# A transformer layer whose W2 is read a second time and split in 512-column pieces late in item 0's attention

### Which function is being tuned?

```python
h = layernorm(x, gamma1, beta1)
Q, K, V = heads(h @ Wq + bq), heads(h @ Wk + bk), heads(h @ Wv + bv)
attn = softmax(where(causal, Q @ K.T / sqrt(32), -inf))
x1 = x + (attn @ V) @ Wo + bo
h2 = layernorm(x1, gamma2, beta2)
ff = gelu(h2 @ W1 + b1, approximate=False) @ W2 + b2     # W1 512x2048, W2 2048x512
return x + g * (x1 + ff - x)
```

### What was edited?

W2 is loaded in two halves ahead of the attention steps, and only its squares and norm are made from that copy: two squares before the first step, two in steps 3 and 4, the norm in steps 5 and 6. Its halves are then read again in steps 10 and 31, each as eight DMAs of one 128x512 block, into the right half of `g_all`'s token columns, as 4 chunks of 128 float32. The splits are made of one block each: ScalarE's in steps 22 to 29 and 37 to 44, VectorE's one step later.

```diff
--- before.py
+++ after.py
@@ -155,10 +155,12 @@
 W1_SUMS = {1: (0, 2), 2: (0, 3), 3: (0, 0), 6: (0, 1), 7: (1, 2), 8: (1, 3), 9: (1, 0), 10: (1, 1)}
 W1_BIAS, STAT_1 = {0: range(0, 4), 1: range(4, 8), 2: range(8, 12), 3: range(12, 16)}, 4
 SPLIT_1 = {8: 2, 10: 3, 12: 0, 14: 1}
-W2_LOAD = {4: 1, 6: 0}
-SQUARE_2 = {10 + n: k for n, k in enumerate(QUARTERS)}
-STAT_2 = 14
-SPLIT_2 = {STAT_2 + 2 + n: k for n, k in enumerate(QUARTERS)}
+SQUARE_2 = {3: 0, 4: 1}
+STAT_2 = 5
+RELOAD_2 = {10: 1, 31: 0}
+W2_ROWS = [FJ // 2 * half + n for half in (1, 0) for n in range(FJ // 2)]
+HIGH_2 = {s: j for s, j in zip([*range(22, 30), *range(37, 45)], W2_ROWS)}
+LOW_2 = {s + 1: j for s, j in HIGH_2.items()}
 SQUARE_1 = {5: 2, 6: 3, 8: 0, 9: 1}
 _ORDER = [("ctx", TT - 1), ("h2", TT - 1)]
 
@@ -283,6 +285,7 @@
         w_in = [sem(f"w_in{m}") for m in range(4)]
         w1_in = [sem("w1_in0"), sem("w1_in1")]
         w2_in = [sem("w2_in0"), sem("w2_in1")]
+        w2_again = [sem("w2_again0"), sem("w2_again1")]
         biases_in, late_in = sem("biases_in"), sem("late_in")
         consts_made = sem("consts_made")
         squared = sem("squared")
@@ -319,6 +322,14 @@
         last_high, last_low = sem("last_high"), sem("last_low")
         f2_filled, out_ready, stored = sem("f2_filled"), sem("out_ready"), sem("stored")
 
+        def w2_late(j):
+
+            s, q = divmod(j % (FJ // 2), FJ // 4)
+            return g_all[:, s, DK * q:DK * (q + 1), T // 2:].bitcast(F32)
+
+        def row_chunks(w):
+            return w.rearrange("p (k c) -> p k c", k=DK)
+
         def hidden_bank(j):
 
             return trans_ps[1] if j == FJ - 1 else dense_ps[j % 2]
@@ -407,6 +418,19 @@
                     sp.dma_start(stacks[row:row + 1, 0, :, :, qt * P:(qt + 1) * P].rearrange("r j d t -> r (j d) t"),
                                  max_rows[NH * part:NH * (part + 1), :]).then_inc(guarded, 16)
 
+            def w2_load(half):
+
+                sp.wait_ge(low_split, SPLITS + DK // 2 * (2 - half))
+                rows = slice(FJ // 2 * half, FJ // 2 * (half + 1))
+                sp.dma_start(w2_stage[:, rows], w2_rows[:, rows]).then_inc(w2_in[half], 16)
+
+            def w2_reload(half):
+
+                sp.wait_ge(squared, SPLITS + 2 * DK)
+                sp.wait_ge(low_split, SPLITS + DK + FJ // 2 * (1 - half))
+                for j in range(FJ // 2 * half, FJ // 2 * (half + 1)):
+                    sp.dma_start(w2_late(j), row_chunks(w2_rows[:, j])).then_inc(w2_again[half], 16)
+
             def rows_out(i, t):
                 store_out(i - 1, t)
 
@@ -423,9 +447,13 @@
                 if i + 1 < B:
                     load_x(i + 1, 0)
                 guard_rows(i, 1)
+                if first:
+                    w2_load(1)
                 z_turn(i, 3)
                 if i + 1 < B:
                     load_x(i + 1, 1)
+                if first:
+                    w2_load(0)
                 for s in range(STEPS):
                     if s in GUARD_AT:
                         guard_rows(i, GUARD_AT[s])
@@ -433,13 +461,8 @@
                         rows_out(i, F_EVAC[s])
                     if s - 1 in ROW_AT and ROW_AT[s - 1] != ROW_JOBS[-1]:
                         row_turn(i, ROW_AT[s - 1])
-                    if first and s in W2_LOAD:
-                        half = W2_LOAD[s]
-                        sp.wait_ge(biased, 2)
-                        sp.wait_ge(low_split, SPLITS + DK // 2 * (2 - half))
-                        rows = slice(FJ // 2 * half, FJ // 2 * (half + 1))
-                        sp.dma_start(w2_stage[:, rows], w2_rows[:, rows]).then_inc(w2_in[half], 16)
-
+                    if first and s in RELOAD_2:
+                        w2_reload(RELOAD_2[s])
             def iteration(i):
                 stack_parts(i, 0)
                 if i > 1:
@@ -689,6 +712,8 @@
                     act.wait_ge(gelu_done, FJ * f + j + 1)
                     if j == 0:
                         act.wait_ge(stacked, 16 * STACK_DMAS * (f + 2))
+                        if f == 0:
+                            act.wait_ge(low_split, SPLITS + DK + FJ)
                     act.activation(g_hi[:, j], probs[:, j % 2], ACT.Copy, scale=scale[:, 4:5]).then_inc(g_high, 1)
 
             def exps(i, g, first):
@@ -701,6 +726,11 @@
                 act.activation(probs[:, g % 3, 0:width], trans_ps[g % 2][:, 0:width], ACT.Exp, bias=log_p,
                                scale=exp_scale).then_inc(exp_done, 1)
 
+            def square_2(k):
+                act.wait_ge(w2_in[k // 2], 16)
+                act.activation(w2_hi[:, 4 * k:4 * k + 4], w2_stage[:, 4 * k:4 * k + 4], ACT.Square,
+                               accum_out=sq_f[:, 1, k:k + 1]).then_inc(squared, 1)
+
             def split_high_1(k):
                 act.wait_ge(scaled, 3)
                 act.activation(w1_hi[:, k], w1_stage[:, k], ACT.Copy,
@@ -754,8 +784,6 @@
                     if 1 <= s <= NG:
                         probs_high(i, s - 1)
                     if s in UNIT_EVAC and i + 1 < B:
-                        if first:
-                            act.wait_ge(low_split, SPLITS + 2 * DK)
                         unit_high(i + 1, UNIT_EVAC[s])
                     if s in ROW_AT:
                         row_high(i, ROW_AT[s])
@@ -763,14 +791,12 @@
                         context_copy(i, *CTX_EVAC[s + 1])
                     if first:
                         if s in SQUARE_2:
-                            k = SQUARE_2[s]
-                            act.wait_ge(w2_in[k // 2], 16)
-                            act.activation(w2_hi[:, 4 * k:4 * k + 4], w2_stage[:, 4 * k:4 * k + 4], ACT.Square,
-                                           accum_out=sq_f[:, 1, k:k + 1]).then_inc(squared, 1)
-                        if s in SPLIT_2:
-                            k = SPLIT_2[s]
+                            square_2(SQUARE_2[s])
+                        if s in HIGH_2:
+                            j = HIGH_2[s]
                             act.wait_ge(scaled, 4)
-                            act.activation(w2_hi[:, 4 * k:4 * k + 4], w2_stage[:, 4 * k:4 * k + 4], ACT.Copy,
+                            act.wait_ge(w2_again[j // (FJ // 2)], 16 * FJ // 2)
+                            act.activation(row_chunks(w2_hi[:, j]), w2_late(j), ACT.Copy,
                                            scale=scale[:, 5:6]).then_inc(high_split, 1)
                 context_copy(i, TT - 1, VP - 1)
 
@@ -798,6 +824,8 @@
                     for k in QUARTERS[1:]:
                         split_high_1(k)
                 z_rows_high(0, t)
+            for k in QUARTERS[0:2]:
+                square_2(k)
             attention(0, True)
             for i in range(1, B):
                 project(i, False)
@@ -1382,11 +1410,10 @@
                     dve.reciprocal(cf, prod[:, 2:3]).then_inc(out_ready, 1)
                     dve.wait_ge(out_ready, 1)
                     dve.tensor_scalar(gates_f[:], gates[:], cf, None, ALU.mult).then_inc(scaled, 1)
-                if s in SPLIT_2:
-                    k = SPLIT_2[s]
-                    dve.wait_ge(high_split, SPLITS + DK + QUARTERS.index(k) + 1)
-                    rows = slice(4 * k, 4 * k + 4)
-                    dve.scalar_tensor_tensor(w2_lo[:, rows], w2_stage[:, rows], scale[:, 5:6], w2_hi[:, rows],
+                if s in LOW_2:
+                    j = LOW_2[s]
+                    dve.wait_ge(high_split, SPLITS + DK + W2_ROWS.index(j) + 1)
+                    dve.scalar_tensor_tensor(row_chunks(w2_lo[:, j]), w2_late(j), scale[:, 5:6], row_chunks(w2_hi[:, j]),
                                              ALU.mult, ALU.subtract).then_inc(low_split, 1)
 
             def attention(i, first):
```

### Where does the old version spend its time?

How to read it: one execution, slowest core, us unless ns; L and a number is a source line. 1 busy time by engine, 2 the same in 40 slices (tenths; PEclk the granted TensorE clock), 3 DMA queues, 4 the chain that set the end, 5 groups by cost and what they waited for, 6 DMA issues and landing times.

```text
span 2579.7 us, 49972 instructions
## 1 busy us (share of the span) xinstructions
PE 2505.6 (97%) x18390; PEld 1331.3 (52%) x18390; DVE 1876.3 (73%) x4914; ACT 1565.8 (61%) x2580; POOL 656.5 (25%) x1308
## 2 busy tenths in 40 slices
PE   7669999999999999999999999999999999999999
PEld 3334555545455554555555455554555545455565
DVE  7877868677676776868577776767767687786872
ACT  5574756657475664757567475665746566475661
POOL 2241322313122131322213132231322213132230
PEclk9579999999999999999999999999999999999999
DMA  6413141321313123131311313122132321314110
GB/s 203 112 20 76 39 95 30 79 50 47 87 38 87 38 55 74 35 90 42 83 34 47 87 38 87 38 71 58 46 80 46 78 42 46 79 38 95 25 43 17
DMA packets 310916, 159.52 MB, mean 62 GB/s; under 512 B 188304, under 2 KB 280464, under 8 KB 310160
## 3 DMA queue, kind: packets, MB, share of 16 engines
q1 hardware_dynamic: 308544, 155.28, 25.8%
q10 hardware_dynamic: 2128, 1.06, 0.2%
HBM read 46.69 MB, written 16.78 MB: 25 GB/s over the span
## 4 chain that ended last, share of the span: by engine, by line
PE 91%; DVE 4%; ACT 2%; issue 1%; DMA 1%; POOL 1%; ACTq 0%; DVEq 0%; POOLq 0%
PE dense L961 24%; PE dense L943 23%; PE score L882 18%; PE score L1013 5%; PE trans L832 5%; PE dense L981 5%; PE value L1032 3%; PE trans L981 2%; PE value L1034 2%; PE trans L943 2%; DVE pt_lo L1169 1%; DVE score L1306 1%; PE score L901 1%; PE trans L901 1%; PE trans L813 1%
## 5 line engine op out<-in xcount | busy, mean ns | idle before, releaser
L701 ACT ACTIVATE probs<-trans,small 128x512 f32<-128x512 f32 (+1 forms) x704 | 518.6, 739 | 299.5 <-PE trans L832 286.5
L961 PE MATMUL dense<-w_hi,g_all 128*128 128x512 f16 x2048 | 638.5, 379 | 0.0
L1169 DVE TENSOR_TENSOR pt_lo<-probs,pt_hi 128x512 f16<-128x512 f32 (+1 forms) x704 | 467.6, 665 | 206.2 <-PE value L1034 154.7
L534 POOL TENSOR_SCALAR_AFFINE_SELECT probs<-probs 128x128 f32<-128x128 f32 (+2 forms) x704 | 299.4, 426 | 1010.7 <-ACT probs L701 1008.9
L943 PE MATMUL dense<-h_all,w_hi 128*128 128x512 f16 x1800 | 535.6, 379 | 0.0
L1306 DVE CUSTOM_DVE_ANT_0 score<-score,mask_wide 128x512 f32<-128x512 f32 (+3 forms) x1024 | 483.0, 508 | 60.2 <-PE score L1013 59.3
L625 ACT ACTIVATE pt_hi<-probs 128x512 f16<-128x512 f32 (+1 forms) x704 | 409.3, 581 | 43.0 <-POOL probs L534 43.0
L961 PE MATMUL dense<-w_lo,g_all 128*128 128x512 f16 x1024 | 387.6, 379 | 0.0
L943 PE MATMUL dense<-h_all,w_lo 128*128 128x512 f16 x900 | 340.8, 379 | 0.0
L685 ACT ACTIVATE probs<-dense,b,small 128x512 f32<-128x512 f32 x225 | 174.9, 777 | 258.9 <-PE dense L943 258.8
L882 PE MATMUL score<-z_all,w_hi 128*128 128x512 f16 x960 | 286.3, 380 | 2.1 <-DVE rmax L1306 1.8
(11 more groups left out here) (189 smaller groups left out, 3495.5 us busy)
## 6 DMA issues: line engine op xcount, KB each, us to landing
stacks<-g_all SPq DMA_DIRECT2D x360, 128.0 KB, 2.4
xn<-in_x SPq DMA_DIRECT2D x64, 256.0 KB, 2.9
out<-att SPq DMA_DIRECT2D x64, 256.0 KB, 2.2
base<-in_x SPq DMA_DIRECT2D x60, 256.0 KB, 2.8
g_all<-in_L_cond_W SPq DMA_DIRECT2D x4, 2048.0 KB, 13.1
stacks<-w_hi SPq DMA_DIRECT2D x24, 128.0 KB, 2.3
stacks<-max_rows SPq DMA_DIRECT2D x128, 4.0 KB, 1.8
h_all<-row_parts SPq DMA_TRANSPOSE x96, 3.1
```

What stands on the lines that cost most here:

```text
L534: pool.affine_select(out=own, in_=own, compare_op=ALU.is_ge, fill=0.0, base=0, pattern=[[0, heads], [1, P]], channel_multiplier=-1).then_i ...
L701: act.activation(probs[:, g % 3, 0:width], trans_ps[g % 2][:, 0:width], ACT.Exp, bias=log_p, scale=exp_scale).then_inc(exp_done, 1)
L961: mm = pe.matmul(ff_bank(t)[:], gsrc[:, j, t * P:(t + 1) * P], wsrc[:, j], start=(n == 0), stop=(n == F_MMS - 1))
L1169: dve.tensor_tensor(pt_lo[:, g % 2, 0:width], probs[:, g % 3, 0:width], pt_hi[:, g % 3, 0:width], ALU.subtract).then_inc(p_low, 1)
```

### What were the times without the change?

| | us |
|---|---|
| measured, median of 3 runs | 2581.97 (2578.55 to 2582.35) |
| profiled execution, its own time | 2581.41 |
| profiled execution, span | 2579.7 |
| PE (TensorE) busy | 2505.6, 97% |
| DVE (VectorE) busy | 1876.3, 73% |
| ACT (ScalarE) busy | 1565.8, 61% |
| chain that ended last, PE's share | 91% |

### What did the forecast say?

In item 0's attention TensorE isn't the limit: ScalarE and VectorE end the waits to 155 us, all three share it after. Sum: -8.5 - 4 + 4 + 5 + 0.5, or -3 us, giving 2579 us, range 2571 to 2588.

### Did it help?

Run time stayed within half a per cent, up by 0.28%.

The changed kernel takes 2588.5 us (2585.45 to 2593.47, 12 runs) against 2581.64 us: 1.0028 of the time before, 95% interval 1.002 to 1.0035, or 6.9 us slower. The profiled executions differ by 5.7 us.

A forecast was written before the change was run, and what follows sets the result against it.

The forecast's parts named there:

- second reload: Reload of W2 in step 31: half a microsecond added.
- way to the other side: Second reload in step 31 holds up step 37's splits and queued transposes: stretch grows 14 us, not 5; 2588 us; slower 0.20.
- 16 small pieces: In 155 to 197 us: about 0.62 us each on ScalarE, 0.7 on VectorE; both then fill the stretch, 5 us more.
- wide splits' removal: Steps 16 to 19: four wide splits leave a VectorE busy 18.48 of 19 us; about 8.5 us gained.
- squares, said to come out even: Four squares leave steps 10 to 13, two return in steps 3 and 4, two precede the first exponential: -4 and +4 us.
- loss at the start: Two squares before the first exponential wait for W2's early half; first copy of probabilities moves from 105.89 to about 110: 4 us lost.
- gain in the old place: Steps 10 to 13, where ScalarE ran back to back: four squares and accumulator reads leave, about 8 us in all.
- a wait that the forecast only moved: ScalarE's wait for the norm, 2.48 us, said only to move, with no gain counted.

### Why was the prediction wrong?

The forecast was 2579 us, a little faster; the kernel took 2588.5 us, 6.9 us slower. The sum had four terms. One was right, and the other three were too low, that of the second reload by most: it had been put at half a microsecond without a reason.

- **The main cause: the second reload, put at half a microsecond, cost 5.9 us.** With this reload alone left out, the kernel took 2582.6 us, no different from the kernel before (ratio 1.0004, interval 0.9996 to 1.0013). It fetches 2 MB in step 31, just ahead of the transpose of the third context tile, for which the output projection waits. The transpose took 5.86 us (3.7 at the same place without the reload, 3.1 in the median of all) and went out 1.4 us late behind 5.65 us of issues; TensorE stood still for 3.95 us (0.36 without the reload) and came back at the low clock, 0.61 us for a matmul instead of 0.38. The longer wait is 3.6 us and the low clock behind it 1.5, so 5.1 of the 5.9 us are seen in this one place. Two issues in place of eight did not help (2591.15 us, the transpose then took 7.70 us), nor did a queue of its own for the reload (2591.26 us, 6.32 us): the DMA engines moved 254 to 311 GB/s from 174 to 180 us, and the transpose that started then landed as late by either queue. In "DMA: Bandwidth & Descriptors", section "Issuing engines are not separate DMA queues", the Trainium skill states what the queues share: DMAs of all issuing engines run on the same DMA engines and interleave. The runs agree in that the second queue brought nothing (6.32 and 7.70 us).
- **The way to the other side had been named, and was given too small a chance.** The forecast said that a reload in step 31 could hold up the transposes behind it, with 2588 us as its time, and a chance of 0.20 for any slower outcome. One half of that story didn't occur: the pieces of step 37 never waited for their data. That its time came out to half a microsecond is in part luck: it charged the reload with 9 us more, where the reload cost 5.9 and the squares and the pieces made up the rest. The order of the program brings the collision about: the reload waits for the last low piece of step 30 (made at 171.9 us), and the transpose for rows that are ready 4 us later (176.2 us).
- **The 16 small pieces, put at 5 us, cost 7.75 us** (with the first reload, which ended no wait on the chain): 2574.85 us without them against 2582.6. The pieces themselves were little dearer than estimated, 0.71 us each on ScalarE and 0.74 on VectorE instead of 0.62 and 0.7. The step that failed is that the stretch grows until ScalarE and VectorE are full, and no further. With the pieces, and no second reload, they were busy 38.1 and 35.3 of 44 us: in each step one engine's work waits for another's, and VectorE's low pieces stand on the chain that ended last, 4.3 us of those 44, ahead of the low parts of the probabilities for which TensorE waits. TensorE also fell to the low clock after such a wait: granted 0.50 from 170 to 175 us, 1.00 without the pieces. How the 7.75 us divide between the two stays open.
- **The wide splits' removal, put at -8.5 us, was right:** -8.7 us, the difference of 2574.85 us and the 2583.57 us of the kernel that has the early squares and the old splits (some -10 us by the two ratios to the kernel before, 0.9974 and 1.0013). So the new form of the split, by itself, gave back 8.7 us and took 7.75.
- **The squares, said to come out even, cost 2.0 us** (2583.57 us with the early loads, squares and norm alone; 1.0 to 5.7 us by its ratio's interval of 1.0004 to 1.0022). The loss at the start was as forecast: the first copy of probabilities came 2.7 us later, by 3.7 if the 0.9 us by which the setup was quicker (its splits of W1 began at 84.49 instead of 85.41 us) are taken off, against 4 forecast, and with the two squares of steps 3 and 4 step 10 came 8.2 us late (9.1 with those 0.9), against 8. What was wrong is the gain in the old place. Those four steps took 10.0 us without the squares instead of 12.4 (9.0 in the kernel with the early squares alone), since the output projection at the low clock had been hidden beneath them: 2.4 to 3.4 us freed, not 8. Part came back in that ScalarE no longer sat 2.48 us idle for the norm, a wait that the forecast only moved.

By terms: -8.7 + 2.0 + 7.75 + 5.9 = +6.95 us, against -8.5 + 0 + 5 + 0.5 = -3 us. Each measured term has an uncertainty of some 3 us; that of the second reload is the best secured, as the same wait is seen in the trace with it and gone without it. Open stays whether the reload in two DMAs is slower than in eight at all: 2.65 us by the medians, with overlapping intervals. In its trace TensorE waits longer (4.41 against 3.95 us), and its low clock lasts into the next group of the output projection (1.06 us for a pair of matmuls that took 0.60 in the changed kernel).

### What carries over to other kernels?

A load that is off the critical path still has a moment at which it fills the DMA engines: list what small DMAs the chain waits for until the load has landed (some 10 us here), and put the load where there are none, which no run here tried; neither another queue nor fewer issues got the transpose past it. When work moves away from a busy engine, ask what ran beneath it, and count only what the steps shrink by. Work that is spread into steps where engines wait for each other in turn isn't simply paid from their idle time: here it cost 7.75 us.

### What did the runs show of the hardware?

A DMA transpose that took 3.7 us without a load of 2 MB beside it (3.1 in the median of the kernel) took 5.86 to 7.70 us with it; and with the load as two DMAs on the other hardware queue it landed only 0.5 us sooner than with the two on its own (183.98 against 184.48 us). After standing still for 3.95 us TensorE came back at the low clock: the five matmuls behind that wait took 2.32 us, at 0.61 us for one that takes 0.38 at the high clock, so the wait cost more than its own length, 5.1 us with the slow matmuls behind it.
